# One core, graph layer and routed feed-forward: the tiles of the second phase are listed in two parts, and its first quads stand beside the first phase's last groups

## The chip, the cores and the metric

One core of a Trainium2 chip runs the kernel. The metric is the device time of one execution in microseconds (us), as a median over runs. Engines: TensorE (PE, its weight loads PEld), VectorE (DVE), ScalarE (ACT), GpSimd (POOL) and SyncE (SP, which issues most DMAs).

## What is computed

128 graphs of 128 nodes with 128 features, 16384 tokens in all. A graph layer comes first, then a feed-forward layer in which each token goes to one of 8 experts.

```python
def gnn(xn, adj, W, b):
    d = jnp.power(jnp.sum(adj, -1), -0.5)
    norm_adj = adj * d[:, :, None] * d[:, None, :]
    return jax.nn.relu(norm_adj @ (xn @ W.T + b))

def ffn(xf, W1, b1, Wg, bg, Wd, bd):
    H = jax.nn.gelu(xf @ W1 + b1, approximate=False)      # 128 -> 512
    probs = jax.nn.softmax(H @ Wg + bg, axis=-1)          # 8 experts
    assign = jnp.argmax(probs, axis=-1)
    for e in range(8):
        y = H @ Wd[e] + bd[e]                             # 512 -> 128
        out = out + jnp.where((assign == e)[:, None], probs[:, e:e + 1] * y, 0.0)

x = x + gnn(layernorm(x), adj, ...)
x = x + ffn(layernorm(x), ...)
```

## The kernel before

**Phase A** goes over 32 groups of four graphs (512 tokens). It is a software pipeline: in step c of `phase_a` each engine's `body` works on group c and on its neighbours. PE transposes the adjacency (L472), multiplies it with the normalized x (L486), applies W (L495), and for the group two steps back transposes the normalized x2 (L503) and computes its hidden layer in four chunks of three matmuls (`hidden_chunk`, L514 to L516, operands split in a high and a low part). For the group three steps back it computes the gate's logits (`gate`, `logits`, L526, L533) and the rank of each token within its expert (`ranks`, L539, L542). DVE makes the statistics, the low part (`low2`, L804), the choice of the expert (`choose_and_normalize`), and, for the group four steps back, the row `index` of each token in a table in HBM. POOL raises to the power -1/2 (L405, L410) and scatters the four tiles of rows into the table (L422). The table has a region for each expert; `base` holds the next free row of each. Steps 32 to 35 start no new group; they drain the pipeline.

**The handover.** After all 32 groups DVE works out from `base` how many tiles of 128 rows each expert has, and so for each of 34 quads (four tiles each, 136 tiles) the first row (`tile_row`) and the expert's weight column (`tile_col`) (L973 to L992, each operation waits for the one before). SP and ACT write a filler tile of 128 rows behind each expert's last row (`fill`, L305), wait for the list (`tab_ok`) and for all scatters (`table_written`, L310), and then load the tiles of quad 0 and 1 (L359, L725, L321). PE waits for `tab_ok` too.

**Phase B** goes over the 34 quads. DVE normalizes the rows (`normalize_b`, L1000), PE transposes them (L581), ACT copies the high part (L731), DVE makes the low part (`low_part`, L1006), PE computes the hidden layer again in four chunks (`hidden_b`, L590 to L592), ACT applies GELU (L736), and PE multiplies each tile with its expert's weights (`expert`, L600). DVE computes the probability, the bias part (L1033) and the result (L1044), which POOL scatters to the output (`store`, L450). SP loads a quad's tiles once the results of the quad six before are there (`load_tiles`, L321).

Each engine runs its instructions in program order, and semaphores order them across engines. So the order of calls within a `body` is the order of work on that engine. Both phases share the PSUM banks, and both used the one buffer `hidden` (phase A its first half, phase B both).

## Time and profile before

| | us |
|---|---|
| median of 3 runs | 549.85 |
| lowest and highest | 548.04, 550.23 |
| the profiled execution's own time | 547.01 |
| its span, first to last instruction | 545.3 |

Busy in the profiled execution: PE 486.9 us (89%), DVE 431.5 (79%), POOL 364.1 (67%), ACT 329.7 (60%). How it is read: a timeline row has the start of an instruction (or of several alike that follow each other) in us from the span's start, its duration, engine, line and operation, output<-input, the count, and in brackets idle time before it with what released it. Matmuls are pipelined, so their durations overlap; the distance from start to start tells what one costs. The granted clock is a share of full speed: 1.00 is 2.4 GHz, 0.50 is 1.2 GHz. A queue such as SPq is that engine's issuing of DMAs.

### The profile page before, as it was taken

Reading aid. Unit: us, or ns where it says so; the run is one execution under the profiler, and the core shown is the slowest. Engines: PE = TensorE matmul, PEld = TensorE weight load, DVE = VectorE, ACT = ScalarE, POOL = GpSimd, SP = SyncE. Lnnn points to the kernel's source line nnn. Section 1 sums busy time; section 2 is a strip of 40 time slices with the busy share of each in tenths; the row PEclk is TensorE's granted clock in tenths of the full one; section 3 lists DMA queues with packets and bytes.
Section 4 is the critical chain, followed back from the end, with each engine's and each line's share of the span. In section 5 each row is a group of like instructions: output and inputs, shape, how many; then the busy total and the mean of one; then the engine's idle time right before and its main releaser. Section 6 shows DMA issues by size and latency. Waiting matters only on the chain.

```text
span 545.3 us, 14737 instructions
## 1 busy us (share of the span) xinstructions
PE 486.9 (89%) x3329; PEld 397.0 (73%) x3330; DVE 431.5 (79%) x1996; ACT 329.7 (60%) x692; POOL 364.1 (67%) x417
## 2 busy tenths in 40 slices
PE   2799999999999999999850899999999999999992
PEld 1577676676667667667520799999999999999992
DVE  5889999999999999999741677777777777777762
ACT  1467877877787787787630555555555555555550
POOL 3336888888888888888772155466666666665664
PEclk9999999999999999999995899999999999999997
DMA  9923233333323423211114232222222222222110
GB/s 224 263 79 100 76 111 115 89 97 114 111 77 108 119 79 105 83 38 36 40 61 109 71 92 82 80 77 84 80 80 80 76 80 77 82 83 82 41 39 15
DMA packets 68978, 48.17 MB, mean 88 GB/s; under 512 B 9011, under 2 KB 64567, under 8 KB 68928
## 3 DMA queue, kind: packets, MB, share of 16 engines
q1 hardware_dynamic: 57824, 29.16, 20.5%
q0 software_dynamic: 8448, 17.52, 9.5%
q10 hardware_dynamic: 2656, 0.92, 0.7%
q8 instruction: 20, 0.33, 0.3%
q14 instruction: 30, 0.25, 0.2%
HBM read 29.42 MB, written 18.66 MB: 88 GB/s over the span
## 4 chain that ended last, share of the span: by engine, by line
PE 44%; POOL 32%; issue 16%; DVE 4%; DMA 2%; ACT 1%; POOLq 0%; ACTq 0%; SPq 0%; DVEq 0%
POOL table L422 19%; POOL pow_out L405 8%; PE ps_h L590 6%; PE ps_h L591 6%; PE ps_h L592 6%; PE ps_f L600 5%; PE ps_g L600 5%; PE ps_a L600 5%; PE ps_u L600 5%; PE ps_x L581 3%; POOL rows L410 3%; POOL rows L419 1%; DMA adj_in<-in_adj_dram 1%; DMA table<-rows,index 1%; POOL out_dram L450 1%
## 5 line engine op out<-in xcount | busy, mean ns | idle before, releaser
L450 POOL DMA_INDIRECT out_dram<-result,token x136 | 135.1, 993 | 78.5 <-DVE result L1044 50.8
L422 POOL DMA_INDIRECT table<-rows,index x128 | 129.8, 1014 | 35.5 <-issue 35.2
L736 ACT ACTIVATE hidden<-ps_h,b_col 128x512 f32<-128x512 f32 x136 | 93.3, 686 | 91.3 <-PE ps_h L592 91.1
L687 ACT ACTIVATE hidden<-ps_h,b_col 128x512 f32<-128x512 f32 x128 | 84.8, 695 | 34.0 <-PE ps_h L516 33.9
L405 POOL TENSOR_TENSOR pow_out<-pow_in,minus_half 128x8 f32<-128x8 f32 x32 | 53.5, 1671 | 30.7 <-DVE pow_in L870 30.2
L590 PE MATMUL ps_h<-yhat_hi,w_hi 128*128 128x512 f32 x136 | 65.3, 480 | 1.6 <-DVE yhat_lo L1006 1.5
L514 PE MATMUL ps_h<-x2hat_hi,w_hi 128*128 128x512 f32 x128 | 56.7, 443 | 7.0 <-DVE x2hat_lo L804 5.2
L486 PEld LDWEIGHTS ps_f<-adj_t,xhat 128*128 128x128 f32 x256 | 33.4, 204 | 33.0 <-issue 30.7
L591 PE MATMUL ps_h<-yhat_lo,w_hi 128*128 128x512 f32 x136 | 54.4, 400 | 0.0
L592 PE MATMUL ps_h<-yhat_hi,w_lo 128*128 128x512 f32 x136 | 53.9, 396 | 0.0
L515 PE MATMUL ps_h<-x2hat_lo,w_hi 128*128 128x512 f32 x128 | 50.8, 397 | 0.0
L516 PE MATMUL ps_h<-x2hat_hi,w_lo 128*128 128x512 f32 x128 | 50.5, 395 | 0.0
L1000 DVE TENSOR_SCALAR yhat<-rows_b 128x128 f32<-128x128 f32 x136 | 38.7, 372 | 9.2 <-DMA rows_b<-table 9.2
L486 PE MATMUL ps_f<-adj_t,xhat 128*128 128x128 f32 x256 | 38.9, 298 | 6.5 <-ACT adj_t L657 4.0
L1033 DVE SCALAR_TENSOR_TENSOR biased<-bd_all,prob,rows_b 128x128 f32<-128x128 f32 x68 | 23.9, 352 | 20.8 <-issue 19.4
L495 PEld LDWEIGHTS ps_u<-gnn_wt,mixed_t 128*128 128x128 f32 x256 | 35.0, 200 | 4.6 <-ACT mixed_t L662 1.9
L879 DVE TENSOR_SCALAR x2hat<-rows 128x128 f32<-128x128 f32 x128 | 38.0, 355 | 0.0
L600 PEld LDWEIGHTS ps_g<-wd_sb,hidden 128*128 128x128 f32 x272 | 35.5, 191 | 3.1
L600 PEld LDWEIGHTS ps_u<-wd_sb,hidden 128*128 128x128 f32 x272 | 35.5, 191 | 3.0
L600 PEld LDWEIGHTS ps_a<-wd_sb,hidden 128*128 128x128 f32 x272 | 35.5, 191 | 3.0 <-issue 0.2
L514 PEld LDWEIGHTS ps_h<-x2hat_hi,w_hi 128*128 128x128 f32 x128 | 24.4, 191 | 17.9 <-issue 12.9
L495 PE MATMUL ps_u<-gnn_wt,mixed_t 128*128 128x128 f32 x256 | 35.7, 285 | 1.4 <-ACT mixed_t L662 1.4
(134 smaller groups left out, 1167.3 us busy)
## 6 DMA issues: line engine op xcount, KB each, us to landing
rows_b<-table SPq DMA_DIRECT2D x132, 69.5 KB
x_in<-in_x_dram SPq DMA_DIRECT2D x32, 256.0 KB, 3.1
adj_in<-in_adj_dram SPq DMA_DIRECT2D x32, 256.0 KB, 3.7
out_dram<-result,token POOLq DMA_INDIRECT x136, 2.3
wd_sb<-in_L_ffn_Wd_dram SPq DMA_DIRECT2D x4, 512.0 KB, 7.9
table<-rows,index POOLq DMA_INDIRECT x128, 2.5
bd_all<-in_L_ffn_bd_dram SPq DMA_DIRECT2D x1, 512.0 KB, 5.8
table<-filler SPq DMA_DIRECT2D x5, 69.5 KB, 3.7
```

What stands on the lines that cost most here:

```text
L405: pool.tensor_tensor(pow_out[:], pow_in[:, T:3 * T], minus_half[:], ALU.pow).then_inc(pow1, 1)
L422: pool.indirect_dma_start(table, bass.IndirectOffsetOnAxis(ap=index[:, g.slot, t:t + 1], axis=0), rows[:, g.slot, t], None).then_inc(scatt ...
L450: pool.indirect_dma_start(out_rows, bass.IndirectOffsetOnAxis(ap=token[:, q.slot, t:t + 1], axis=0), result[:, q.slot, t], None, bounds_ch ...
L486: last = pe.matmul(ps_f[:, t * P:(t + 1) * P], xhat[:, t], adj_t[:, t], start=True, stop=True)
L495: last = pe.matmul(ps_u[:, t * D:(t + 1) * D], mixed_t[:, t * P:(t + 1) * P], gnn_wt[:], start=True, stop=True)
L514: pe.matmul(ps_h[c % 2][:], w1_hi[:, w], x2hat_hi[:, g.slot2], start=True, stop=False)
L590: pe.matmul(ps_h[c % 2][:], w1_hi[:, w], yhat_hi[:, q.slot2], start=True, stop=False)
L591: pe.matmul(ps_h[c % 2][:], w1_hi[:, w], yhat_lo[:, q.slot2], start=False, stop=False)
L592: pe.matmul(ps_h[c % 2][:], w1_lo[:, w], yhat_hi[:, q.slot2], start=False, stop=True).then_inc(bh_ps, 1)
L600: last = pe.matmul(ps_y[t][:, 0:D], hidden[:, q.slot2, c, t * P:(t + 1) * P], wd_sb[:, c, bass.ds(col, D)], start=(c == 0), stop=(c == HC ...
L687: act.activation(hidden[:, 0, c], ps_h[c % 2][:], ACT.Gelu, bias=b1_col[:, c:c + 1]).then_inc(h_sb, 1)
L736: act.activation(hidden[:, q.slot2, c], ps_h[c % 2][:], ACT.Gelu, bias=b1_col[:, c:c + 1]).then_inc(bh_sb, 1)
```

## The change

The list is made twice. The first part is made by DVE in step 31 from `base` as it stood after 24 groups (`rows_ready` at the end of step 27), and covers 22 quads of full tiles. SP then waits for the scatters of those 24 groups alone and loads quads 0 to 5. Steps 33 to 35 of phase A (`both`) run together with quad steps 0 to 2: each engine runs phase A's body, then phase B's. Quad 0's normalization, transposes and copies are put into steps 32 and 33. `ranks` moves into phase B's body there. The second part of the list (the remaining 12 quads) is made by DVE after quad step 3; SP writes all eight filler tiles ahead of its load of quad 10 and waits for all scatters ahead of its load of quad 11. `hidden` is split into `hidden` for phase A and `hidden_q` with two halves for phase B. The number of quads stays 34. The diff, cut where only names, declarations or sizes change:

```diff
--- before.py
+++ after.py
@@ -44,6 +44,10 @@
 COPIED_BIASES = 2
 DVE_TILES = 3
 UA, UB = 6, 6
+EARLY_GROUPS = 24
+EARLY_QUADS = (EARLY_GROUPS * GT - E * (P - 1)) // GT
+LATE_QUADS = QUADS - EARLY_QUADS
+LIST_QUADS = max(EARLY_QUADS, LATE_QUADS)
 
 
 class Step:
...
@@ -265,6 +273,7 @@
 
 
         A_FIRST, A_LOOP, A_END = -1, UA + 1, GROUPS - 7
+        JOIN = GROUPS + 1
         B_LOOP, B_END = UB + 1, QUADS - 9
         assert (A_END - A_LOOP) % UA == 0 and (B_END - B_LOOP) % UB == 0
 
@@ -275,11 +284,17 @@
             with eng.Fori(0, (A_END - A_LOOP) // UA) as k:
                 for j in range(UA):
                     body(k, A_LOOP + j)
-            for c in range(A_END, GROUPS + 4):
+            for c in range(A_END, JOIN):
                 body(0, c)
 
+        def both(body_a, body_b):
+
+            for c in range(JOIN, GROUPS + 4):
+                body_a(0, c)
+                body_b(0, c - JOIN)
+
         def phase_b(eng, body):
-            for c in range(-1, B_LOOP):
+            for c in range(GROUPS + 4 - JOIN, B_LOOP):
                 body(0, c)
             with eng.Fori(0, (B_END - B_LOOP) // UB) as k:
                 for j in range(UB):
@@ -304,10 +319,9 @@
                 r = eng.value_load(fill_row[0:1, e:e + 1], min_val=0, max_val=E * REGION - P)
                 eng.dma_start(table[bass.ds(r, P)], filler[:]).then_inc(fill_in, 16)
 
-        def table_written(eng):
-            eng.wait_ge(fill_in, 16 * (1 + E))
+        def table_written(eng, groups):
             for s in range(UA):
-                eng.wait_ge(scattered[s], 16 * T * len(range(s, GROUPS, UA)))
+                eng.wait_ge(scattered[s], 16 * T * len(range(s, groups, UA)))
 
         def tile_start(eng, n, t):
             return eng.value_load(tile_row[t:t + 1, bass.ds(n, 1)], min_val=0, max_val=E * REGION)
@@ -345,30 +359,31 @@
                         sp.dma_start(wd_sb[:, h].rearrange("p (e o) -> p e o", e=E),
                                      wd[:, h * P:(h + 1) * P].rearrange("e p o -> p e o")).then_inc(experts_in, 16)
 
-            phase_a(sp, body)
-
-
-
-            sp.dma_start(table[E * REGION:E * REGION + P], filler[:]).then_inc(fill_in, 16)
-            fill(sp, range(E // 2))
-            sp.wait_ge(tab_ok, 1)
-            first = [tile_start(sp, 0, t) for t in range(T // 2)]
-            table_written(sp)
-
-            for t in range(T // 2):
-                sp.dma_start(rows_b[:, 0, t], table[bass.ds(first[t], P)]).then_inc(b_load[0], 16)
-            load_tiles(sp, Step(UB, 0, 1), range(T // 2))
-            for n in range(2, UB):
-                load_tiles(sp, Step(UB, 0, n), range(T))
-
-            def body(k, c):
+                if isinstance(k, int) and c == 2:
+                    sp.wait_ge(v1_setup, 2)
+                    sp.dma_start(table[E * REGION:E * REGION + P], filler[:]).then_inc(fill_in, 16)
+                if isinstance(k, int) and c == GROUPS - 1:
+                    sp.wait_ge(listed, 1)
+                    table_written(sp, EARLY_GROUPS)
+                    for n in range(UB):
+                        load_tiles(sp, Step(UB, 0, n), range(T))
+
+            def body_b(k, c):
+                if isinstance(k, int) and c == UB - 1:
+                    fill(sp, range(E))
+                    sp.wait_ge(listed, 2)
+                if isinstance(k, int) and c == B_LOOP - 1:
+                    sp.wait_ge(fill_in, 16 * (1 + E))
+                    table_written(sp, GROUPS)
                 q = quad(k, c + UB - 1)
                 if q and not (q.fixed and q.n < UB):
 
                     sp.wait_ge(res_ok, T * (q.n - UB + 1))
                     load_tiles(sp, q, range(T))
 
-            phase_b(sp, body)
+            phase_a(sp, body)
+            both(body, body_b)
+            phase_b(sp, body_b)
 
         @block.gpsimd
         def _(pool):
...
@@ -453,11 +468,13 @@
                         result[:, q.slot, t], None, bounds_check=last_token, oob_is_err=False,
                     ).then_inc(stored[q.slot], 16)
 
-            def body(k, c):
+            def body_b(k, c):
                 if q := quad(k, c - 1):
                     store(q)
 
-            phase_b(pool, body)
+            phase_a(pool, body)
+            both(body, body_b)
+            phase_b(pool, body_b)
             for s in range(UB):
                 pool.wait_ge(stored[s], 16 * T * len(range(s, QUADS, UB)))
 
...
@@ -563,20 +580,19 @@
                     hidden_chunk(two, 1)
                 if cur:
                     linear(cur)
+                if isinstance(k, int) and c == JOIN:
+                    yhat_transposes(Step(UB, 0, 0))
                 if two:
                     hidden_chunk(two, 2)
                     hidden_chunk(two, 3)
-                if three:
+                if three and not (isinstance(k, int) and c >= JOIN):
                     ranks(three)
-
-            phase_a(pe, body)
-
-            pe.wait_ge(experts_in, 16 * HC)
-            pe.wait_ge(tab_ok, 1)
 
             def yhat_transposes(q):
                 pe.wait_ge(yhat_ok, q.n + 1)
                 after(pe, ylo_sb, q.n)
+                if q.fixed and q.n == 0:
+                    pe.wait_ge(x2lo_sb, GROUPS)
                 for t in range(T):
                     last = pe.transpose(ps_x[:, t * P:(t + 1) * P], yhat[:, t], ident[:])
                 last.then_inc(yt_ps, 1)
@@ -586,6 +602,8 @@
                     pe.wait_ge(yhi_sb, q.n + 1)
                     pe.wait_ge(ylo_sb, q.n + 1)
                 after(pe, bh_sb, HC * q.n + c - 1)
+                if q.fixed and q.n == 0 and c < 2:
+                    pe.wait_ge(h_sb, HC * GROUPS - 1 + c)
                 w = slice(c * P, (c + 1) * P)
                 pe.matmul(ps_h[c % 2][:], w1_hi[:, w], yhat_hi[:, q.slot2], start=True, stop=False)
                 pe.matmul(ps_h[c % 2][:], w1_hi[:, w], yhat_lo[:, q.slot2], start=False, stop=False)
@@ -595,14 +613,22 @@
             def expert(q, t, col):
                 if t == 0:
                     pe.wait_ge(bh_sb, HC * (q.n + 1))
+                if q.fixed and q.n == 0:
+                    pe.wait_ge((at_sb, m_sb, agg_ok, lt_sb)[t], GROUPS)
+                    if t == 0:
+                        pe.wait_ge(experts_in, 16 * HC)
                 after(pe, res_ok, T * (q.n - 1) + t + 1)
                 for c in range(HC):
-                    last = pe.matmul(ps_y[t][:, 0:D], hidden[:, q.slot2, c, t * P:(t + 1) * P],
+                    last = pe.matmul(ps_y[t][:, 0:D], hidden_q[:, q.slot2, c, t * P:(t + 1) * P],
                                      wd_sb[:, c, bass.ds(col, D)], start=(c == 0), stop=(c == HC - 1))
                 last.then_inc(y_ps, 1)
 
-            def body(k, c):
+            def body_b(k, c):
                 prev, cur, nxt = quad(k, c - 1), quad(k, c), quad(k, c + 1)
+                if isinstance(k, int) and c == 0:
+                    pe.wait_ge(listed, 1)
+                if isinstance(k, int) and c == B_LOOP - 1:
+                    pe.wait_ge(listed, 2)
 
                 if cur:
                     hidden_b(cur, 0)
@@ -612,6 +638,9 @@
                     yhat_transposes(nxt)
                 if cur:
                     hidden_b(cur, 1)
+                three = group(k, c + JOIN - 3)
+                if isinstance(k, int) and three:
+                    ranks(three)
                 if prev:
                     col1 = expert_column(pe, prev, 1)
                     expert(prev, 0, col0)
...
@@ -750,8 +773,13 @@
                 act.activation(tanh_half[:], rows_b[:, q.slot, :, C_BELOW:C_BELOW + E], ACT.Tanh, scale=0.5
                                ).then_inc(tanh_ok, 1)
 
-            def body(k, c):
+            def body_b(k, c):
                 cur, nxt = quad(k, c), quad(k, c + 1)
+                if isinstance(k, int) and c == 0:
+                    act.wait_ge(listed, 1)
+                    act.wait_ge(bd_in, 16)
+                if isinstance(k, int) and c == B_LOOP - 1:
+                    act.wait_ge(listed, 2)
                 if cur:
                     gelu_b(cur, 0)
                 if nxt:
...
@@ -944,6 +973,50 @@
                 if one:
                     normalize2(one, 1, T)
 
+
+            def rows_ready():
+
+                dve.tensor_tensor(count_f[:], base[0:T], first_row[:, 0:E], ALU.subtract).then_inc(list_step, 1)
+
+            def make_list(first, end, last):
+
+                n = end - first
+                count = 16 if last else 0
+
+                def step(ins):
+                    nonlocal count
+                    count += 1
+                    ins.then_inc(list_step, 1)
+                    dve.wait_ge(list_step, count + 1)
+
+                dve.wait_ge(list_step, count + 1)
+                step(dve.tensor_scalar(count_i[:], count_f[:], float(P - 1) if last else 0.0, None, ALU.add))
+                step(dve.tensor_scalar(ntile_i[:], count_i[:], P.bit_length() - 1, None, ALU.logical_shift_right))
+                step(dve.tensor_copy(ntile_f[:], ntile_i[:]))
+                step(dve.tensor_tensor(ntile_upto[:], upto[:], ntile_f[:].rearrange("p (a e) -> p a e", a=1
+                                       ).to_broadcast([T, E, E]), ALU.mult))
+                step(dve.tensor_tensor(row_step[:], first_row[:, 1:E + 1], first_row[:, 0:E], ALU.subtract))
+                step(dve.tensor_reduce(last_tile[:, 1:E + 1], ntile_upto[:], AX_X, ALU.add))
+                step(dve.scalar_tensor_tensor(jump[:], ntile_f[:], -float(P), row_step[:], ALU.mult, ALU.add))
+                step(dve.tensor_tensor(passed[:, 0:n], tile_no[:, 0:n].rearrange("p (j a) -> p j a", a=1).to_broadcast(
+                    [T, n, E]), last_tile[:, 1:E + 1].rearrange("p (a e) -> p a e", a=1).to_broadcast(
+                    [T, n, E]), ALU.is_ge))
+                step(dve.tensor_tensor(jumped[:, 0:n], passed[:, 0:n], jump[:].rearrange("p (a e) -> p a e", a=1
+                                       ).to_broadcast([T, n, E]), ALU.mult))
+                step(dve.tensor_reduce(tile_e[:, 0:n], passed[:, 0:n], AX_X, ALU.add))
+                step(dve.tensor_reduce(tile_r[:, 0:n], jumped[:, 0:n], AX_X, ALU.add))
+                step(dve.scalar_tensor_tensor(tile_r2[:, 0:n], tile_no[:, 0:n], float(P), tile_r[:, 0:n],
+                                              ALU.mult, ALU.add))
+                dve.tensor_scalar(tile_col[:, first:end], tile_e[:, 0:n], float(E - 1), float(D), ALU.min, ALU.mult)
+                dve.tensor_scalar(tile_row[:, first:end], tile_r2[:, 0:n], first_row[:, 0:1], float(E * REGION),
+                                  ALU.add, ALU.min).then_inc(listed, 1)
+                if not last:
+                    step(dve.tensor_scalar(last_cut[:], last_tile[:], float(T * n), None, ALU.min))
+                    step(dve.tensor_tensor(taken[:], last_cut[:, 1:E + 1], last_cut[:, 0:E], ALU.subtract))
+                    dve.wait_ge(listed, 1)
+                    dve.scalar_tensor_tensor(first_row[:, 0:E], taken[:], float(P), first_row[:, 0:E],
+                                             ALU.mult, ALU.add).then_inc(list_step, 1)
+
             def body(k, c):
                 far, nxt, one, two, three, four = (group(k, c + d) for d in (2, 1, -1, -2, -3, -4))
                 if isinstance(k, int) and c == A_FIRST:
@@ -951,6 +1024,8 @@
                 statistics(nxt, one, four, Step(UA, k, c + 1).n)
                 if isinstance(k, int) and c == A_FIRST:
                     fold_gnn_b()
+                if isinstance(k, int) and c == GROUPS - 1:
+                    make_list(0, EARLY_QUADS, False)
                 if two:
                     low2(two)
                 if far:
@@ -958,39 +1033,14 @@
                 choose_and_normalize(three, nxt, one)
                 if isinstance(k, int) and c == 0:
                     split_w1()
-
-            phase_a(dve, body)
-
-
-            steps = [0]
-
-            def link(ins):
-                steps[0] += 1
-                ins.then_inc(tab_step, 1)
-                dve.wait_ge(tab_step, steps[0])
-
-            dve.wait_ge(row_ok, GROUPS)
-            dve.tensor_copy(fill_row[:], base[0:1, :]).then_inc(fill_ok, 1)
-            link(dve.tensor_tensor(count_f[:], base[0:T, :], region0[0:T, :], ALU.subtract))
...
-            link(dve.tensor_scalar(tile_col[:], tile_e[:], float(E - 1), float(D), ALU.min, ALU.mult))
-            dve.engine_nop().then_inc(tab_ok, 1)
+                if isinstance(k, int) and c == EARLY_GROUPS + 3:
+                    rows_ready()
+                if isinstance(k, int) and c == JOIN - 1:
+                    dve.wait_ge(bd_in, 16)
+                    normalize_b(Step(UB, 0, 0))
+                if isinstance(k, int) and c == JOIN:
+                    low_part(Step(UB, 0, 0))
+                    normalize_b(Step(UB, 0, 1))
 
             def normalize_b(q):
                 dve.wait_ge(b_load[q.slot], 16 * T * (q.nth + 1))
...
@@ -1061,9 +1109,18 @@
                 if cur:
                     probability(cur)
                     add_bias(cur)
-
-            dve.wait_ge(bd_in, 16)
-            phase_b(dve, body)
+                if isinstance(k, int) and c == GROUPS + 4 - JOIN:
+                    dve.wait_ge(row_ok, GROUPS)
+                    dve.wait_ge(list_step, 16)
+                    dve.tensor_copy(fill_row[:], base[0:1, :]).then_inc(fill_ok, 1)
+                    rows_ready()
+                    dve.wait_ge(list_step, 17)
+                    make_list(EARLY_QUADS, QUADS, True)
+                    dve.wait_ge(listed, 2)
+
+            phase_a(dve, body)
+            both(body, body_b)
+            phase_b(dve, body_b)
 
 
 # ---- launch: one core; inputs and outputs as the reference has them ----
...
```

## Rows read from the trace of the kernel before

**Rows 1.** The page, the chain that ended last: its shares by engine.
```profile
PE 44%; POOL 32%; issue 16%; DVE 4%; DMA 2%; ACT 1%; POOLq 0%; ACTq 0%; SPq 0%; DVEq 0%
```
**Rows 2.** Windows: length, busy by engine, granted clock, DMA share, GB/s.
```profile
283.37:298.53 15.16, 0.00 (x0) 0.03 (x1) 5.23 (x23) 0.00 (x0) 5.55 (x7) 0.51 0.39 105
...
333.83:530.04 196.21, 196.21 (x1385) 179.45 (x1384) 148.33 (x542) 109.43 (x231) 119.96 (x145) 1.00 0.26 75
```
**Rows 3.** The chain in order of time, 280 to 312 us: start, us, what.
```profile
289.31 4.32 DMA table<-rows,index
...
294.45 2.72 DMA rows_b<-table
```
**Rows 4.** Timeline of DVE, 276 to 322 us: the choice's end, the tile list.
```profile
276.38 0.19 DVE L942 TENSOR_TENSOR chosen<-cand,best 128x32 bf16<-128x32 f32 x1
...
284.16 0.15 DVE L974 TENSOR_TENSOR count_f<-base,region 4x8 f32<-4x8 f32 x1
...
285.60 0.43 DVE L982 TENSOR_TENSOR passed<-tile_no,last_tile 4x272 f32<-4x272 f32 x1
286.07 0.43 DVE L985 TENSOR_TENSOR jumped<-passed,jump 4x272 f32<-4x272 f32 x1
...
287.87 0.17 DVE L992 TENSOR_SCALAR tile_col<-tile_e 4x34 int32<-4x34 f32 x1
```
**Rows 5.** Timeline of DVE, 246 to 276 us.
```profile
260.04 0.69 DVE L804 TENSOR_TENSOR x2hat_lo<-ps_x,x2hat_hi 128x512 fp32r<-128x512 f32 x1
...
275.17 0.29 DVE L903 TENSOR_REDUCE logit<-ps_r 128x32 f32<-128x128 f32 x1 [1.39 <-PE ps_r L533]
```
**Rows 6.** Timeline of PE, 246 to 276 us.
```profile
261.02 0.48 PE L514 MATMUL ps_h<-x2hat_hi,w_hi 128*128 128x512 f32 x1
...
272.60 1.06 PE L526 MATMUL ps_g<-hidden,wg_sb 128*32 128x512 f32 x8 [0.16 <-ACT hidden L687]
...
274.88 0.48 PE L514 MATMUL ps_h<-x2hat_hi,w_hi 128*128 128x512 f32 x1
```
**Rows 7.** Timeline of ACT, 238 to 300 us: the last GELUs of phase A.
```profile
277.61 1.39 ACT L687 ACTIVATE hidden<-ps_h,b_col 128x512 f32<-128x512 f32 x2 [0.36 <-PE ps_h L516]
```
**Rows 8.** Timeline of PE, 276 to 322 us: a body of phase B.
```profile
313.41 0.48 PE L590 MATMUL ps_h<-yhat_hi,w_hi 128*128 128x512 f32 x1
...
314.19 0.60 PE L581 MATMUL ps_x<-ident,yhat 128*128 128x128 f32 x4
...
315.33 1.05 PE L600 MATMUL ps_a<-wd_sb,hidden 128*128 x8
...
320.22 0.48 PE L590 MATMUL ps_h<-yhat_hi,w_hi 128*128 128x512 f32 x1
```
**Rows 9.** Timeline of SP's queue, 238 to 300 us: filler writes, then tile loads.
```profile
285.28 4.06 SPq L305 DMA_DIRECT2D table<-filler  x4
...
295.56 4.69 SPq L321 DMA_DIRECT2D rows_b<-table  x5
```
**Rows 10.** Timeline of DVE, 276 to 322 us: parts of a phase B body.
```profile
316.93 0.68 DVE L1006 TENSOR_TENSOR yhat_lo<-ps_x,yhat_hi 128x512 fp32r<-128x512 f32 x1
...
318.12 1.15 DVE L1000 TENSOR_SCALAR yhat<-rows_b 128x128 f32<-128x128 f32 x4
...
320.50 0.35 DVE L1044 SCALAR_TENSOR_TENSOR result<-ps_g,prob,biased 128x128 f32<-128x128 f32 x1 [0.99 <-PE ps_g L600]
```
**Rows 11.** Windows: a slice after PE's restart, two at the end.
```profile
304.00:304.50 0.50, 0.50 (x3) 0.38 (x2) 0.21 (x1) 0.50 (x3) 0.00 (x0) 0.73 0.47 118
...
534.00:535.00 1.00, 0.90 (x8) 0.71 (x7) 0.77 (x4) 0.00 (x0) 0.00 (x0) 1.00 0.20 66
...
539.00:540.00 1.00, 0.00 (x0) 0.00 (x0) 0.00 (x0) 0.00 (x0) 0.84 (x1) 0.90 0.02 1
```
**Rows 12.** Timeline of PE, 0 to 40 us: early and later transposes.
```profile
6.76 1.09 PE L472 MATMUL ps_a<-ident,adj_in 128*128 128x128 f32 x4 [6.76 <-DMA adj_in<-in_adj_dram]
...
34.67 0.60 PE L472 MATMUL ps_a<-ident,adj_in 128*128 128x128 f32 x4
```

80 lines of the change are left out of this document (32 added, 48 removed).

## The prediction

> **What bounds the kernel now.** Read the chain that ended last first, then windows over the stages, then the stretch where phase A hands over to phase B. The chain is shared: PE holds 44% of it and POOL 32% [rows 1]. POOL's share is phase A (powers and scatters), PE's share is phase B, where the windows show PE busy for all of 196.21 us at full clock [rows 2]. Neither of these two loops is edited. Between them lies a hole: from 283.37 to 298.53 us PE has not one matmul, at a granted clock of 0.51 [rows 2].
>
> The chain in time says what fills it [rows 3]: POOL's last scatter is issued at 289.31 us and takes 4.32 us to its DMA's landing, the first table tiles take 2.72 us to arrive, then VectorE makes yhat and PE can transpose it. So the handover waits for every row of every group, though the first tiles need only early rows. That wait is what the change attacks. It pays with VectorE work put in two places where VectorE is late already.
>
> **Part 1, the first tile list (added in group step 31).** The old list runs from 284.16 to 288.04 us, fifteen small operations each waiting for the one before, 3.88 us; the four over 272 elements are spaced by 0.47 us, which leaves 0.18 for each of the other eleven [rows 4]. The new list covers 22 quads, 176 elements. Between 0.18 at 8 elements and 0.47 at 272 that is about 0.37 us each, so four cost 0.4 us less; three more small steps (row_step, last_cut, taken) and the move of first_row put 0.5 us back, and count_f is made earlier. I take 3.9 us.
> VectorE runs in order. Behind the list stands the low half of group 29 (L804), which began at 260.04 and took 0.69 us; PE's first hidden matmul of that group began at 261.02 [rows 5, 6]. Now the low half ends at 260.04 + 3.9 + 0.69 = 264.6, and PE starts at about 264.7: 3.7 us of PE idle. Behind it on PE stand the group's hidden chunks and the last `linear`, then the ReLU, x1 and so on, so the whole tail shifts. Nothing in it has 3.7 us of slack, as PE was busy nearly without a break up to there. Bounds: 0 (if the tail absorbs it) and 4.2; I take 3.7.
>
> **Part 2, the join itself.** I walk PE in the old trace's times and add the 3.7 us at the end. Step 33's gate starts at 272.60, its first hidden chunk at 274.88 [rows 6]. Two chunks end at 276.4, the new transposes of quad 0 add 0.45, two more chunks end at 278.4. The transposed tile needs ScalarE's copy, which now goes between the GELUs: the old pair of GELUs at 277.61 takes 1.39 us [rows 7], so with a copy at 277.3 the first of them ends at 278.65, and quad 0's first chunk starts at 278.75. VectorE is ready: group 30's choice ends at 276.57 [rows 4], and the low part follows the copy by 278.7.
> From phase B's rows: a chunk takes 0.78 us (313.41 to 314.19), transposes and a chunk 1.14, a whole body 6.81 [rows 8]; so four transposes are 0.36, and the four experts' tiles 3.3, 0.8 to 0.9 each. Quad 0: chunk (279.5), wait for quad 1's yhat and its transposes (280.2), chunk (281.0), ranks of group 30 (281.1), chunk (281.9), about 0.35 wait for a GELU, chunk (283.0).
> Step 34: gate, a wait for ScalarE's copy, and the logits take what they took in step 33, 272.60 to 274.88 [rows 6], with ScalarE's last GELU ahead about 2.4 us: 285.4. Then chunk, transposes, chunk: 287.3. The ranks of group 31 now wait for its choice: VectorE comes out of quad 0's probabilities and biases at about 286.1, places group 30 (four small operations, an estimate of 0.65), chooses (275.17 to 276.57, so 1.4 us [rows 4, 5]): 288.15. PE loses 0.9 us and goes on at 288.4. The body's remaining pieces, four experts and two chunks, take 4.9 us: 293.3. Step 35 has nothing for PE.
> At that point PE starts quad 2, which it did at 313.41 [rows 8]. Gain 20.1 us. This holds the hole and also the cold restart behind it, where the clock was back only after 304 [rows 11].
> Cover for what is counted at nothing: quad loads. SP issues 5 tiles in 4.69 us [rows 9], so 4.4 us a quad; starting at 263.6, quad 0 is issued by 268.0 and lands by 270.7 (2.72 us [rows 3]); its yhat is wanted once VectorE is through with step 32, at about 274.5. Quads 1 to 5 follow every 4.4 us, each wanted later than it lands; if this cover went, PE would pay each late microsecond. The scatters of the first 24 groups that SP waits for are four group steps old. POOL has the last scatter put behind store(0); only the late loads want it, some 40 us later.
>
> **Part 3, the second list (after quad 3).** Twelve quads, 96 elements: four steps of 0.28, the rest as before, with the count and the filler rows: 3.35 us. Behind it on VectorE is the low part of quad 5. In steady state that part ends at 317.6 (316.93 + 0.68) and PE wants it at 320.22; the next normalization ends at 319.25, its transposes come at 321.0 [rows 8, 10]. The smaller slack, 1.75 us, decides: 3.35 - 1.75 = 1.6 us, and I take 1.7 since the join leaves VectorE a little late. It waited 0.99 us per quad for PE [rows 10], so it recovers and this is paid once. Bounds: 0 and 3.4.
> The filler writes move to SP ahead of quad 10's load: before, SP issued four in 4.06 us [rows 9], so eight take 8.2 to 9.9. The load of quad 10 then lands some 21 us after quad 3's results, and is wanted 25 us after them: free, with 4 us to spare. Two more memsets, one filler write in step 2 and the moved ranks: nothing, within 0.3 us either way.
>
> **The sum.** 20.1 - 3.7 - 1.7 = 14.7 us, taken as 14.8. The profiled execution's span is 545.3 us, and its time 547.01: it would come to 530.5 and 532.2. The median of the timed runs is 549.85, 2.8 above the profiled one; carried over to it, 535.0. Differences within 0.5% (2.75 us) count as no change.
>
> **The rivals.**
> *A, the clock falls in the new stall.* PE idles for 3.7 us in step 31. For it: the hole at 283 to 298 ran at 0.50, and after PE restarted at its end the clock rose only within 304.0 to 304.5, where the slice means 0.73 [rows 2, 11]. Against it: in the slice from 539 to 540, with PE at 0.00, the clock still means 0.90 [rows 11]; PE's last matmul ends within 534 to 535, so the clock outlived more idle time than this stall has. If it falls, some 5 us of matmuls run at half speed, of which about 4 show: gain 11, time 539.
> The Trainium skill, "TensorE: Matmul & The Clock Gate", section "The HAM clock gate", says that an idle engine is put back to 1.2 GHz and must work before it gets 2.4 GHz again; by that rule this change adds a place where the clock could be lost, and the rival's 539 would be the result. That such a fall and late return exist, this trace agrees with: 0.50 in the hole.
> *B, the join is bound by VectorE and ScalarE.* In steps 33 to 35 VectorE carries both bodies. By my walk it works close to PE's pace; if each of the three steps loses 2 us more to round trips than I count, the gain is 9 and the time 541.
> *C, slower than before.* The clock falls in step 31 and does not come back while PE is broken up by waits: in the start of the kernel PE is patchy, and its matmuls ran at half pace for long: four transposes took 1.09 us at 6.76, where four at 34.67 took 0.60 [rows 12]. Between 264.7 and the regular quads lie some 24 us of full-clock PE work. At half speed that costs nearly as much again, up to 20 to 22 us, so the gain of 14.8 turns into a loss of 6: 556. It decides from about 18 us of work done at half clock.
> *D, the change does not start early.* Were the first loads or SP's wait late until group 31 is scattered, only the cold part would move: no more than 1 or 2 us gained, less the two lists' 5.4: 552. The scatters' age speaks against it.
> *E, the lists are covered.* If both hide in slack, the gain is the full 20.1: 529.7.
>
> **Chances.** My forecast with its small errors (532 to 538): 0.66. A: 0.10. B: 0.12. C: 0.03. D with other ways to no change: 0.04. E: 0.05. For 8 times in 10 the range reaches to E's and B's ends, 529.5 to 541.0. Faster by over 0.5%: 0.93; same 0.03; slower 0.04.
>
> **What would show it.** In the changed profile: PE idle of about 3.7 us ahead of the first hidden matmul of step 31, released by x2hat_lo; no PE gap over 1 us between that and quad 2 except those named; the granted clock 1.00 through the join; a PE wait on yhat_lo and on yhat around quads 5 and 6 that sums to 1.7 us; 6.80 us a quad after it and the same end. The prediction is wrong if the clock shows 0.5 in the join, if the first list costs PE far less than its length, or if VectorE's lag spreads over several quads.

## The result and the profile after

| | before | changed |
|---|---|---|
| median, us | 549.82 | 536.35 |
| lowest and highest (4 runs each) | 548.04, 550.23 | 535.90, 538.32 |
| profiled execution's time, span | 547.01, 545.3 | 535.90, 534.0 |

The ratio is 0.9765, with an interval of 0.9743 to 0.9787: 13.5 us less. The kernel is faster, and 536.35 lies in the range, 1.35 above the 535.0 forecast. In the profiled executions the shortfall is larger: 11.3 us gained where 14.8 were forecast. The page of the changed kernel (span, busy time, the slices that show the handover, and the chain's shares) answers to [rows 1]:

```profile
span 534.0 us, 14762 instructions
PE 485.8 (91%) x3329; PEld 395.7 (74%) x3330; DVE 434.7 (81%) x2015; ACT 329.9 (62%) x692; POOL 365.2 (68%) x419
PE   2599999999999999999787998999999999999992
PEclk9989999999999999999989999999999999999997
PE 46%; POOL 28%; issue 15%; DVE 6%; ACT 2%; DMA 1%; DVEq 0%; POOLq 0%; SPq 0%; ACTq 0%
```

PE's busy time is as before; what has gone is the hole. PE's timeline through the join, and further on around quads 5 and 6, answers to [rows 3, 6, 8]:

```profile
258.17 0.66 PE L520 MATMUL ps_x<-ident,x2hat 128*128 128x128 f32 x4
...
265.68 0.47 PE L531 MATMUL ps_h<-x2hat_hi,w_hi 128*128 128x512 f32 x1 [3.60 <-issue]
...
271.17 0.64 PE L520 MATMUL ps_x<-ident,x2hat 128*128 128x128 f32 x4
...
278.45 1.07 PE L543 MATMUL ps_g<-hidden,wg_sb 128*32 128x512 f32 x8 [0.16 <-ACT hidden L718]
...
282.21 0.60 PE L597 MATMUL ps_x<-ident,yhat 128*128 128x128 f32 x4
...
284.56 0.47 PE L608 MATMUL ps_h<-yhat_hi,w_hi 128*128 128x512 f32 x1 [0.35 <-DVE yhat_lo L1056]
...
288.82 1.06 PE L543 MATMUL ps_g<-hidden,wg_sb 128*32 128x512 f32 x8
292.49 0.63 PE L550 MATMUL ps_r<-ident,logits_t 128*128 128x128 f32 x4 [2.61 <-DVE index L873]
292.88 0.48 PE L608 MATMUL ps_h<-yhat_hi,w_hi 128*128 128x512 f32 x1
...
295.60 1.15 PE L622 MATMUL ps_a<-wd_sb,hidden_q 128*128 x8 [0.51 <-issue]
...
300.59 0.48 PE L608 MATMUL ps_h<-yhat_hi,w_hi 128*128 128x512 f32 x1
301.38 0.60 PE L597 MATMUL ps_x<-ident,yhat 128*128 128x128 f32 x4
...
322.13 0.48 PE L608 MATMUL ps_h<-yhat_hi,w_hi 128*128 128x512 f32 x1 [0.89 <-issue]
...
323.74 0.66 PE L597 MATMUL ps_x<-ident,yhat 128*128 128x128 f32 x4 [0.67 <-DVE yhat L1050]
```

The 15.2 us hole has become four smaller waits: 3.60 us ahead of step 31's first hidden chunk, 2.61 ahead of the last group's logits at 292.49, and 0.89 and 0.67 around quads 5 and 6. The first and the last two were forecast; the second was not. VectorE's timeline says whom they wait for:

```profile
260.85 0.15 DVE L993 TENSOR_SCALAR count_i<-count_f 4x8 int32<-4x8 f32 x1
...
264.80 0.15 DVE L1017 SCALAR_TENSOR_TENSOR first_row<-taken,first_row 4x8 f32<-4x8 f32 x1
264.88 0.69 DVE L833 TENSOR_TENSOR x2hat_lo<-ps_x,x2hat_hi 128x512 fp32r<-128x512 f32 x1
...
288.44 0.17 DVE L1062 TENSOR_SCALAR soft<-tanh_half 128x32 f32<-128x32 f32 x1
...
291.44 0.35 DVE L1083 SCALAR_TENSOR_TENSOR biased<-bd_all,prob,rows_b 128x128 f32<-128x128 f32 x1 [0.40 <-issue]
291.71 0.18 DVE L856 TENSOR_TENSOR place<-ps_r,base 128x32 f32<-128x32 f32 x1
...
292.16 0.19 DVE L873 TENSOR_REDUCE index<-place_own 128x4 int32<-128x32 f32 x1
```

The first list stands from 260.85 to 264.95 straight ahead of `x2hat_lo`, so "issue" in PE's first bracket means VectorE here. The placing of group 30 (291.71 to 292.35) stands behind quad 0's probabilities and bias parts (from 288.44). The windows show the clock (columns after the stretch: length, then PE, PEld, DVE, ACT, POOL busy, then granted clock, DMA share, GB/s):

```profile
265.00:266.00 1.00, 0.33 (x2) 0.31 (x3) 0.96 (x3) 0.00 (x0) 0.69 (x2) 1.00 0.01 0
266.00:267.00 1.00, 1.00 (x6) 0.76 (x5) 0.90 (x6) 0.35 (x1) 0.71 (x1) 0.92 0.60 110
267.00:268.00 1.00, 1.00 (x5) 0.91 (x4) 1.00 (x4) 0.69 (x2) 0.96 (x1) 0.50 0.58 132
270.00:271.00 1.00, 1.00 (x5) 0.67 (x3) 0.48 (x1) 0.96 (x3) 0.00 (x0) 0.88 0.34 72
265.68:271.17 5.49, 5.49 (x25) 4.57 (x26) 2.83 (x11) 3.16 (x7) 1.92 (x2) 0.69 0.43 91
300.59:307.40 6.81, 6.81 (x52) 6.23 (x50) 5.81 (x23) 3.77 (x9) 3.77 (x4) 1.00 0.30 84
```

After the 3.60 us stall the clock fell to 0.50, and in this execution it fell only when PE was already at work again. The 25 matmuls from the first hidden chunk to the next x2 transposes took 5.49 us; in the kernel before they took 3.92 us (from 261.02). From quad 2 on, a quad takes 6.81 us at 1.00, as before.

**The account.** I count from step 31's transposes (258.17, before 257.37), since nothing ahead of them is edited in a way that PE shows. From there to the end it was 287.9 us and is 275.8: 12.1 gained, where 20.1 - 3.7 - 1.7 = 14.7 were forecast.

| piece | forecast | measured |
|---|---|---|
| transposes to first hidden chunk, 3.65 before | +3.7 | 7.51, so +3.86 |
| first hidden chunk to next transposes, 3.92 before | 0 | 5.49, so +1.57 |
| step 32, 6.86 before | 0 | 6.48, so -0.38 |
| step 33's gate to quad 2 | 20.7 long | 278.45 to 300.59: 22.14 long, so +1.44 |
| quad 3's transposes to the end, 231.11 before | +1.7 | 232.62, so +1.51 |

14.7 - 0.16 - 1.57 + 0.38 - 1.44 + 0.19 = 12.1. The other 0.8 us of the profiled difference is phase A itself, which reached step 31 later; the run of the unchanged kernel below shows that this varies.

### The profile page after: what moved, and what is told of

Read it like the earlier page. It is cut to its first block, busy times and chain, and to the rows that moved or that the text cites. A ratio compares the mean times of both kernels' runs of the same rounds, so it can differ in the third digit from the quotient of the medians.

```text
span 534.0 us, 14762 instructions
## 1 busy us (share of the span) xinstructions
PE 485.8 (91%) x3329; PEld 395.7 (74%) x3330; DVE 434.7 (81%) x2015; ACT 329.9 (62%) x692; POOL 365.2 (68%) x419
## 4 chain that ended last, share of the span: by engine, by line
PE 46%; POOL 28%; issue 15%; DVE 6%; ACT 2%; DMA 1%; DVEq 0%; POOLq 0%; SPq 0%; ACTq 0%
POOL table L439 15%; POOL pow_out L422 9%; PE ps_h L608 6%; PE ps_h L610 6%; PE ps_h L609 6%; PE ps_a L622 5%; PE ps_f L622 5%; PE ps_g L622 5%; PE ps_u L622 5%; PE ps_x L597 3%; POOL rows L427 2%; POOL rows L436 1%; ACT hidden L718 1%; PE ps_g L543 1%; PE ps_f L503 1%
## 5 line engine op out<-in xcount | busy, mean ns | idle before, releaser
L759 ACT ACTIVATE hidden_q<-ps_h,b_col 128x512 f32<-128x512 f32 x136 | 93.4, 687 | 94.2 <-PE ps_h L610 94.2
L718 ACT ACTIVATE hidden<-ps_h,b_col 128x512 f32<-128x512 f32 x128 | 85.1, 696 | 37.9 <-PE ps_h L533 37.6
L622 PEld LDWEIGHTS ps_a<-wd_sb,hidden_q 128*128 128x128 f32 x272 | 35.5, 191 | 3.5 <-issue 0.8
L622 PEld LDWEIGHTS ps_g<-wd_sb,hidden_q 128*128 128x128 f32 x272 | 35.6, 191 | 3.0
L622 PEld LDWEIGHTS ps_u<-wd_sb,hidden_q 128*128 128x128 f32 x272 | 35.5, 191 | 3.0
L704 ACT ACTIVATE agg<-ps_u,dinv 128x128 f32<-128x128 f32 x128 | 36.3, 368 | 1.9 <-PE ps_u L512 1.9
```

What stands on the lines that cost most here:

```text
L622: last = pe.matmul(ps_y[t][:, 0:D], hidden_q[:, q.slot2, c, t * P:(t + 1) * P], wd_sb[:, c, bass.ds(col, D)], start=(c == 0), stop=(c == H ...
L718: act.activation(hidden[:, c], ps_h[c % 2][:], ACT.Gelu, bias=b1_col[:, c:c + 1]).then_inc(h_sb, 1)
L759: act.activation(hidden_q[:, q.slot2, c], ps_h[c % 2][:], ACT.Gelu, bias=b1_col[:, c:c + 1]).then_inc(bh_sb, 1)
```

## Experiments

Ratios are to runs of the kernel before on the same chip. The changed kernel is "this kernel" in what follows; diffs are against it. The kernels came in three groups, with 547.61, 547.66 and 549.28 us as the median of before, so ratios are compared across groups, not times. Even ratios carry only so far: the changed kernel itself gave 0.9765 in the result above and 0.9806 in the first group here, and these intervals do not meet. Where less than some 0.4% (2 us) is at stake between groups, the argument rests on the traces.

**1. The changed kernel again (changed_again).** No edit.

> The changed kernel once more, as the control of this group of runs. Theory S (stall, then clock): about 536 us, a PE idle of 3.6 us ahead of group 29's hidden matmuls, followed by some 3 us at half clock, and the group period of phase A shows whether 8.07 us (instead of 8.00 in the kernel before) belongs to the kernel or to the run. Rival R (the clock fall was chance of that one execution): the granted clock stays 1.00 there.

Measured: 537.37 us, ratio 0.9806 (0.9789 to 0.9823), so 10.2 us less than before where the result had 13.5. The stall and the fall are there again, and a window ahead of the restart shows the clock:

```profile
266.23 0.77 PE L531 MATMUL ps_h<-x2hat_hi,w_hi 128*128 128x512 f32 x1 [3.62 <-issue]
...
272.95 0.64 PE L520 MATMUL ps_x<-ident,x2hat 128*128 128x128 f32 x4
```

```profile
265.00:266.00 1.00, 0.00 (x0) 0.00 (x0) 0.93 (x5) 0.00 (x0) 0.95 (x1) 0.74 0.21 71
```

Here the clock fell within the stall, with PE at 0.00. The first matmul already runs at half pace (0.77 against 0.47) and the piece takes 6.72 us, 2.8 more than before. So the fall's cost differs from execution to execution, by when it comes: 1.6 in one profile, 2.8 in the other. 1.2 us of the 3.3 between the two results is this; the rest is not explained.

**2. The first list spread over steps 27 to 30 (list1_spread).** The list needs only the state after 24 groups, so its 15 or so steps can stand one by one in four group steps. `make_list` becomes a generator that yields after each step; nothing of it is left in step 31:

```diff
-                    make_list(0, EARLY_QUADS, False)
+                def list_part():
+                    if isinstance(k, int) and EARLY_GROUPS + 3 <= c < GROUPS - 1:
+                        if c == EARLY_GROUPS + 3:
+                            rows_ready()
+                        advance(first_list, (4, 4, 3, 99)[c - EARLY_GROUPS - 3])
```

> The first tile list is cut in four pieces that stand where VectorE waits for GpSimd's power in group steps 27 to 30, in place of one block of 4 us in step 31. Same operations, same number. Theory S: PE's idle ahead of group 29's hidden matmuls is gone (3.9 us) and so is the fall of the clock behind it (1.6 us), less 0.4 that was caught up later: 5 us less than the control, about 531. Rival T (the block's cost is in the tail's other slack, and only the idle is moved): under 2 us less, 534 to 535, with a new idle later in the tail.

Measured: 532.30 us, ratio 0.9719 (0.9700 to 0.9738). The window over step 31:

```profile
259.83:267.35 7.52, 7.38 (x60) 5.54 (x57) 5.55 (x28) 6.02 (x13) 6.11 (x8) 1.00 0.48 114
```

Step 31 is back to 7.52 us, before 7.57, with no wait and the clock at 1.00. From its start to the end it is 270.8 us, against 277.3 in changed_again: 6.5 less, which is the 3.6 of stall and the 2.8 of half clock. Step 31 starts 1.1 later, as VectorE has little room in steps 27 to 30 either, and 5.4 remain (the medians say 5.1). So stall and fall have one cause, the list's place.

**3. About half of the first list left in step 31 (list1_half).** As 2, with (3, 2, 2, 1) of its steps in 27 to 30 and the rest in step 31.

> Eight of the first list's steps stand in the slack of group steps 27 to 30, the other seven and the operations behind them stay in one block in step 31. Theory S: PE idles about 2 us there. If the clock falls only for a long idle, it stays at 1.00, and the time is 3.3 us under the control (1.9 of idle, 1.6 of clock), about 533. If it falls for any idle of this size, half pace shows again, and the gain is 1.9, about 534.5.

Measured: 533.13 us, ratio 0.9746 (0.9723 to 0.9770).

```profile
263.77 0.47 PE L531 MATMUL ps_h<-x2hat_hi,w_hi 128*128 128x512 f32 x1 [1.47 <-issue]
```

```profile
263.77:267.67 3.90, 3.90 (x25) 3.17 (x26) 2.14 (x11) 2.72 (x7) 2.98 (x4) 1.00 0.44 99
```

PE idles for 1.47 us and the same 25 matmuls take 3.90 us: this shorter stall costs its own length and no clock. That separates the stall from the fall.

**4. The early start taken back in part (wait_29).** SP waits for the scatters of 29 groups, not 24:

```diff
-                    table_written(sp, EARLY_GROUPS)
+                    table_written(sp, GROUPS - 3)
```

> SP waits for the scatters of the first 29 groups instead of 24 before the first tile loads; the list still covers the same rows, so only the start of the loads moves. Theory: the worth of the overlap is the early data. The 29th group's scatter lands at about 283 us, quad 0 lands 6 us later, and VectorE, PE and ScalarE stand still behind quad 0's normalization, which comes at 289 instead of 276.8: 12.5 us more, and 1 to 2 more for a clock that falls: 549 to 551. Rival: the tail's other waits hide part, under 8 us more, 544 or less.

Measured: 547.49 us (one run), with 547.61 before: no better than before, and better than the 549 to 551 that my theory gave.

```profile
289.09 1.09 PE L550 MATMUL ps_r<-ident,logits_t 128*128 128x128 f32 x4 [10.55 <-DVE index L873]
```

VectorE's timeline, just ahead of that placing:

```profile
287.28 1.11 DVE L1050 TENSOR_SCALAR yhat<-rows_b 128x128 f32<-128x128 f32 x4 [11.41 <-DMA rows_b<-table]
```

The hole is back inside phase A: PE waits 10.55 us for VectorE's placing, which stands in program order behind quad 0's normalization, and that waits 11.41 us for its rows. So the gain hangs on the early rows, and the two phases standing in one program order make a late load stop phase A too.

**5. Group 30's placing ahead of quad 0's probabilities (place_early).** PE's `logits` overwrites the PSUM bank `ps_r`, so it waits until VectorE has placed the group whose ranks lie there. In this kernel VectorE does that in the next `statistics`, behind quad 0's body. Here it is done inside that body:

```diff
-                statistics(nxt, one, four, Step(UA, k, c + 1).n)
+                placed_before = isinstance(k, int) and c == JOIN + 1
+                statistics(nxt, one, None if placed_before else four, Step(UA, k, c + 1).n)
...
+                if isinstance(k, int) and c == 0:
+                    statistics(None, None, group(0, JOIN - 3), 0)
                 if prev:
                     results(prev, 0)
```

> VectorE places group 30 (the operations that free the ranks' PSUM bank) ahead of quad 0's probability and bias instead of behind them. In the changed kernel PE waits 2.6 us with group 31's logits for it. Theory L (the logits wait for the bank): they start about 1.6 to 1.8 us earlier, but the choice of group 31 still stands behind the biases and the ranks wait for it on PE, so 0.5 to 1.3 us of gain, about 535.4. Rival M (the wait is for ScalarE's copy of the logits): no gain, the logits start where they did.

Measured: 536.77 us, ratio 0.9810 (0.9789 to 0.9831), by time not to be told from changed_again. The trace tells more:

```profile
282.99 0.60 PE L597 MATMUL ps_x<-ident,yhat 128*128 128x128 f32 x4
...
291.46 0.66 PE L550 MATMUL ps_r<-ident,logits_t 128*128 128x128 f32 x4 [0.81 <-ACT logits_t L723]
...
294.53 0.19 PE L556 MATMUL ps_r<-chosen,earlier 128*128 128x32 bf16 x1 [0.55 <-DVE chosen L971]
...
295.49 1.15 PE L622 MATMUL ps_a<-wd_sb,hidden_q 128*128 x8 [0.68 <-ACT hidden_q L759]
...
301.26 0.60 PE L597 MATMUL ps_x<-ident,yhat 128*128 128x128 f32 x4
```

The 2.61 us wait is 0.81, for ScalarE's copy as in every step; but from quad 0's transposes to quad 3's it takes 18.27 us against 19.17 (and 19.06 in changed_again), only 0.9 less. The wait for the choice, which the forecast had, now appears in its place, and the experts wait 0.68. They start 1.02 us after the choice ends (294.47); in this kernel it is 1.03 (294.57 to 295.60). So there too the choice sets the experts' start, by way of the ranks ahead of them; what fills that 1.0 us is not shown.

**6. The ranks behind the experts as well (place_ranks).** As 5, and PE's `ranks` in quad step 1 is moved from ahead of the experts to behind them:

```diff
-                if isinstance(k, int) and three:
+                if isinstance(k, int) and three and c == 0:
                     ranks(three)
...
                     expert(prev, 3, expert_column(pe, prev, 3))
+                if isinstance(k, int) and three and c == 1:
+                    ranks(three)
```

> As place_early, and PE computes group 31's ranks at the end of quad step 1 instead of ahead of its first expert tiles. Theory L: with the ranks out of the way the 0.5 us idle ahead of the first expert tile goes too; 1.8 to 2.6 us under the changed kernel, about 534. Rival M: 0.5 at most.

Measured: 533.25 us, but from 530.93 to 536.28; ratio 0.9728 (0.9695 to 0.9761). Quad 0's transposes stand at 284.82 and quad 3's at 301.74: 16.92 us, 1.35 less than in 5 and 2.2 less than in this kernel. No wait is left ahead of the first experts. By the medians it is 4.1 us below changed_again, more than the 2.2 that this stretch gives. The two waits were in line behind one another, so mending the first alone brought less than half; moving the ranks alone was not run.

**7. The second list spread over quad steps 2 to 4 (list2_spread).**

```diff
-                if isinstance(k, int) and c == GROUPS + 4 - JOIN:
+                if isinstance(k, int) and c == 2:
...
-                    make_list(EARLY_QUADS, QUADS, True)
+                    advance(second_list, 4)
+                if isinstance(k, int) and c == 3:
+                    advance(second_list, 5)
+                if isinstance(k, int) and c == 4:
+                    advance(second_list, 99)
```

> The second tile list is cut in three pieces behind quad steps 2, 3 and 4, each of some 1.2 us, below VectorE's slack of 1.75 us. Theory: the two PE idles at quad 5 (0.9 and 0.7 us) are gone: 1.5 us less, about 534.9. Rival: the pieces add up because VectorE is late from the join: still 0.5 to 1.5 us of idle, no gain.

Measured: 535.50 us, ratio 0.9779 (0.9756 to 0.9801).

```profile
302.45 0.60 PE L597 MATMUL ps_x<-ident,yhat 128*128 128x128 f32 x4
...
316.31 0.66 PE L597 MATMUL ps_x<-ident,yhat 128*128 128x128 f32 x4
...
323.18 0.61 PE L597 MATMUL ps_x<-ident,yhat 128*128 128x128 f32 x4
```

No bracket is left at quads 5 and 6. From quad 3's transposes to the end (533.5) it is 231.05 us: the 231.11 of the kernel before. So the second list's price is 1.5 us and vanishes whole.

**8. All three together (all_three).** 2, 6 and 7 in one kernel.

> The three edits together: first list spread over steps 27 to 30, group 30 placed early and group 31's ranks late, second list in three pieces. If the three costs are separate and sum: 5 + 2.2 + 1.5 = 8.7 us under the changed kernel, about 527.7. Rival (they cover each other, since each delays the same chain of VectorE): 5 to 6.5 us less, 530 to 531.5.

Measured: 528.41 us, ratio 0.9651 (0.9631 to 0.9672), 0.7 above the expected 527.7. The x2 transposes stand at 226.56, 235.22, 243.98, 252.80 and 260.59: steps 27 to 29 take 8.7 to 8.8 us each where this kernel takes some 8.1, so the spread list gives back 1.7 us ahead of step 31. That is what experiment 10 tries to mend.

**9. The stall filled with work (stall_filled).** The first list stays in step 31; PE gets fourteen 512-column matmuls to do meanwhile.

```diff
+                if c == 0 and g.fixed and g.n == GROUPS - 3:
+                    pe.wait_ge(h_sb, HC * g.n - 1)
+                    for _ in range(14):
+                        pe.matmul(ps_h[0][:], w1_hi[:, 0:P], x2hat_hi[:, 1 - g.slot2], start=True, stop=True)
```

> The changed kernel with 14 extra matmuls of 512 columns (0.235 us each, 3.3 us) on PE in the stall of group step 31; their result is overwritten and not used. VectorE's list and PE's wait stay. This parts the clock from the idle. Theory S: the granted clock stays 1.00, the next x2 transposes come 3.9 us after the first hidden matmul instead of 5.5 to 6.7, and the time is 1.6 to 2.7 us under the changed kernel, about 534.5. Rival: the half pace comes from something else (VectorE, memory) and stays: no gain.

Measured: 536.32 us, ratio 0.9761 (0.9733 to 0.9788). PE's timeline, then two windows:

```profile
262.21 3.51 PE L527 MATMUL ps_h<-x2hat_hi,w_hi 128*128 128x512 f32 x14
266.06 0.47 PE L535 MATMUL ps_h<-x2hat_hi,w_hi 128*128 128x512 f32 x1 [0.34 <-issue]
...
291.64 1.08 PE L554 MATMUL ps_r<-ident,logits_t 128*128 128x128 f32 x4 [2.66 <-DVE index L877]
```

```profile
266.06:269.97 3.91, 3.90 (x25) 3.19 (x26) 2.38 (x11) 2.72 (x7) 1.92 (x2) 1.00 0.46 105
291.64:294.00 2.36, 2.36 (x8) 1.96 (x9) 1.07 (x6) 0.00 (x0) 1.90 (x3) 0.50 0.33 91
```

With the same list at the same place, the 25 matmuls behind it take 3.91 us at 1.00. So PE's own idleness brings the fall, and nothing else that VectorE's list does. But now the clock fell with the 2.66 us wait ahead of 291.64, where it had held in this kernel's profiles, and some 1.0 us was lost again (quad 0's to quad 3's transposes 20.08 us). From step 31 (258.56) to the end it is 275.8 us, as in this kernel and 1.5 less than in changed_again. The 1.6 to 2.7 us that were expected in the time are not shown: its ratio is this kernel's 0.9765 and is below changed_again's 0.9806, and this group has no run of this kernel.

**10. All three, with finer placing (fine).** As 8, but only 8 of the first list's steps stand in steps 27 to 30, (1, 2, 2, 3); of the rest two stand ahead of step 31's choice and the others behind it, both behind `low2`:

```diff
+                if isinstance(k, int) and c == GROUPS - 1:
+                    advance(first_list, 2)
...
+                choose_and_normalize(three, nxt, one, list_part)
+                if isinstance(k, int) and c == GROUPS - 1:
+                    advance(first_list, 99)
```

> As all_three, with the first list in six smaller pieces cut to VectorE's waits (1, 2, 2 and 3 steps in group steps 27 to 30, two behind the low part of step 31, the rest at that step's end). In all_three the group steps 27 to 30 took 8.7 us instead of 8.1 three times. Theory: what does not fit in the wait for GpSimd's power is paid; with smaller pieces 1 to 2 us less than all_three, about 526.8, if quad 0's rows, now asked for some 8 us later, still land ahead of their use. Rival: the loads are late by up to 2 us and take the gain back: 528 or more.

Measured: 527.79 us, ratio 0.9618 (0.9594 to 0.9643); 526.8 was expected. PE's x2 transposes of step 31, step 33's gate, and quad 3's transposes:

```profile
259.33 0.63 PE L520 MATMUL ps_x<-ident,x2hat 128*128 128x128 f32 x4
...
274.35 1.06 PE L543 MATMUL ps_g<-hidden,wg_sb 128*32 128x512 f32 x8 [0.16 <-ACT hidden L720]
...
294.77 0.60 PE L597 MATMUL ps_x<-ident,yhat 128*128 128x128 f32 x4
```

Steps 27 to 30 together take 32.8 us instead of 34.0; from 259.33 to the end it is 266.4 us, 266.9 in all_three. The intervals of the two touch, so time alone doesn't tell them apart; the trace does by 1.2 us ahead of step 31. No VectorE row waits for `rows_b`, so the later end of the list delays no load that counts. This is the best version found: 21.5 us below before by the medians (549.28), where the change is 13.5 or 10.2 below.

**11. The kernel before, with a profile (before_again).** No change.

> The kernel before once more, for its trace. Theory P (phase A's group period of 8.00 or 8.07 us differs from run to run): the step with group 29's x2 transposes starts between 257 and 259 us, as in the changed kernels. Rival Q (the change slows phase A by 0.06 us a group): it starts again at 257.4 or less.

Measured: 548.34 us (one run; 549.28 is its group's median).

```profile
258.79 0.65 PE L503 MATMUL ps_x<-ident,x2hat 128*128 128x128 f32 x4
```

The unchanged kernel reaches step 31 at 258.79 here, at 257.37 in the first profile; the changed one at 258.17 and 258.72. So the 0.8 us that this kernel seemed to lose in phase A is within what one execution differs from another. From step 31 to the end it is 287.8 us, the same as the 287.9 of the first profile.

## Why the prediction held, and which steps failed

**The number, in part by luck.** The profiled time was to be 532.2 us and was 535.90, so 3.7 over: 2.6 in the pieces of the account, 0.8 ahead of step 31, the rest rounding and the ends of the span. The median was only 1.35 over. The forecast carried the 2.8 us between profile and median of the kernel before over to the changed one, where they were 0.45; that hid most of the shortfall.

**The mechanism held.** The hole was a wait for all rows, and early rows take it away. The join has no hole [rows 2]; wait_29 takes the early rows away and with them the whole gain. Rival D is out. Rival C is out too: the clock came back within step 31, in the window 270 to 271 that means 0.88. Rival B in its form, 2 us lost in each of three steps, is out, though one of its round trips was real.

**The first list's place: right.** 3.7 us of stall forecast, 3.86 measured; 2 shows that it is the list.

**The clock in step 31: this step failed.** The forecast held that the clock stays at 1.00 and put 0.10 on rival A. It fell in all six profiled executions of kernels with this stall, and cost 1.6 to 2.8 us. A had the mechanism right and the price too high (4). What misled me was the end of the kernel before, where the granted clock outlived PE's last matmul [rows 11]. I read it as a clock that outlasts such an idle time. It only comes down after a while. The next window of that same trace shows it, and the forecast did not take it in (PE's busy time is the first figure behind the length, the clock the third from the end):

```profile
540.00:541.00 1.00, 0.00 (x0) 0.00 (x0) 0.00 (x0) 0.00 (x0) 0.14 (x1) 0.50 0.02 1
```

In step 31 it was at 1.00 in the window 265 to 266, with the stall nearly over, and at 0.50 in 267 to 268, with PE at work. An idle engine at the end of a program has no work left by which the price of a late fall could be seen.
The Trainium skill, "TensorE: Matmul & The Clock Gate", section "The HAM clock gate", says that an idle engine is put back to 1.2 GHz and must work before it has 2.4 GHz again. By that rule the trace agrees: 0.50 behind a stall of 3.60 us and 1.00 again only after PE had worked through most of 265.68 to 271.17.

**The join's length: a wait was missed.** The walk gave 20.7 us from step 33's gate to quad 2; it was 22.14. In its pieces: to step 34's gate 10.4 forecast and 10.37 measured, with quad 0's first chunk at 284.56 where the walk, shifted to this trace's gate, gives 284.60. From that gate to the chunk behind the logits 2.4 forecast and 4.06 measured. From there to quad 2 7.9 forecast, 7.71 measured. The middle piece counted "a wait for ScalarE's copy" ahead of the logits and nothing else. `logits` also waits for the bank `ps_r`, which VectorE frees by placing the group before, and the walk itself had that placing at the end of quad 0's biases. It put the placing on the path of the ranks, where it cost 0.9, and not on that of the logits, where the same placing costs more and sooner. The ranks' own wait did not show, but the 0.51 us ahead of the first expert hangs on the same choice (5). Experiments 5 and 6 show both: with the placing moved the ranks' wait appears (0.55), and with both moved 2.2 us go. By the forecast's own sign, no PE gap over 1 us but those named, this step failed.

**The second list: right.** 1.7 forecast, 1.51 measured, in two waits whose sum is 1.56; 7 takes it away whole.

**What was costed at nothing.** SP's loads and fillers, from its timeline in this kernel:

```profile
265.51 26.45 SPq L335 DMA_DIRECT2D rows_b<-table  x24
...
329.44 8.62 SPq L320 DMA_DIRECT2D table<-filler  x8
```

1.10 us a tile, 4.4 a quad, as forecast, and fillers of 8.62 us in the forecast's 8.2 to 9.9; no PE wait behind them names a DMA. Right.

**The price of the hole.** From step 33's gate to quad 3's transposes it was 41.59 us before, is 22.93 in this kernel, and 20.42 in fine (274.35 to 294.77): 18.7 and 21.2 gained, where the walk had 20.1. Rival E, the lists covered, came near in all_three and fine, which gain 19.1 and 21.0 us in all (0.0349 x 547.66 and 0.0382 x 549.28); but these two also have the placing and the ranks moved. So the change leaves some 8 to 10 us lying, by where it puts small work of VectorE and PE, and not by what it does with the rows.

## What to carry to other kernels

When two phases are laid over each other, take each wait of each engine's program and ask which instruction of the other phase now stands ahead of its releaser; a buffer that is freed late is a wait as much as an operand that is made late. A chain of tiny operations can cost its whole length to an engine behind it, and then the clock as well; spread over steps 27 to 30, the first list added 0.5 us to them (fine) or 1.7 (all_three), instead of 5.4 to 6.4 of stall and fall. A stall like the 3.6 us one here, amid dense matmuls, is to be priced at its length and some 2 us on top (1.6 to 2.8 in six traces). Two waits in a line are to be mended together.

## What was not expected of the hardware

The clock and the idle time ahead, over all profiled executions (the piece is that from step 31's first hidden chunk to the next x2 transposes):

| PE idle, us | kernels | clock | the piece, us |
|---|---|---|---|
| 3.60 to 3.62, step 31 | this one, changed_again, wait_29, place_early, place_ranks, list2_spread | fell in 6 of 6 | 5.49, 6.72, 5.50, 6.54, 6.68, 6.61 |
| 1.47, step 31 | list1_half | stayed | 3.90 |
| 0.34, after fourteen matmuls more | stall_filled | stayed | 3.91 |
| 2.4 to 2.7, ahead of the last logits | this one, changed_again, list1_spread, list1_half, list2_spread | stayed in 5 | |
| the same | stall_filled, wait_29 | fell in 2 | |

The same stall costs 1.6 us in two executions and 2.6 to 2.8 in four. In the two (this kernel and wait_29) the clock still meant 1.00 in the microsecond ahead of PE's restart and fell behind it; in the four it fell within the stall, and PE's first matmul took 0.76 to 0.77 us. A wait of about 2.6 us sometimes brings the fall and sometimes not. What decides when the fall comes stays open; no run here was made for it. It is also the likeliest reason why place_ranks, which keeps the 3.6 us stall, spreads over 5.3 us, but that was not shown, as only one of its executions has a trace.
